# An attention and mixture-of-experts layer: expert weights loaded and split in pieces, query blocks built in quarters, two steps of the order moved

## The chip, the cores and the metric

One Trainium2 chip, all 8 cores. Each core runs the same program on its own 4 of the 32 sequences; nothing passes between cores. The time is that of the slowest core, in microseconds (us). Before the change: 306.58 us, median of 3 runs (303.36 to 306.96).

## The reference

For 32 sequences of 256 rows of 128 numbers, in float32:

```python
x = x + attn(layernorm(x))     # 16 heads of 8; score = q.k + q.rel_k[dist]; softmax; ctx = p@v + p@rel_v[dist]
                               # dist = clip(key - query, -64, 64) + 64
x = x + ffn(layernorm(x))      # logits = x@gate; the 2 largest of 8, softmax over them
                               # sum over experts e: w_e * (silu(x@w0[e]) * (x@w1[e])) @ wo[e]
```

Each of w0[e] and w1[e] is 128 x 256, each wo[e] is 256 x 128: 128 KB apiece, 1 MB for each of the three stacks.

## The kernel before

**Slots.** Four sequences (b = 0..3) are handled as 8 units u of 8 heads each. A unit is cut into 8 slots of 32 queries, so attention has 64 slots. Every engine runs a loop over `slot` (85 in all) and the order of its work is written out by hand. In each slot TensorE makes the `scores` (L488; its first matmul is L507, so L507 marks where a slot begins), then chain work, `band_transposes` (L532) and `transposes` (L521). Every fourth slot it also makes a `context` (L544). VectorE takes the row maxima (`max_of`, L950) and ScalarE the exponentials (L801). From slot 27 on (`FFN_SLOT`) one half of an expert's hidden layer (L590 to L594) is put into each slot, then its output (L606).

**The detour through memory.** The relative-position part needs a diagonal band of the probabilities. SyncE stores them to `pscr` in HBM (`store_p`, L284 to L290, one store per slot as soon as the exponentials of that slot are there). In every even slot it loads the band of the two slots before (`load_prel`, L292 to L301: four loads, after a wait for the landing of their stores). TensorE waits for that load in `band_transposes` two slots later (L539). SyncE's queue is one queue: what stands behind a waiting instruction waits too. The loads of weights and inputs are in the same queue.

**Weights.** w0 is loaded whole into `stage` (L313, 1 MB, slot 2). GpSimd splits it three slots later into a high part (L422) and a low part (L424), each one instruction over 128 x 2048. w1 goes the same way in slot 9, after a wait that w0 is split; wo is loaded in slot 20 (L319, 1 MB). `stage` is the memory of `ffn`, which the experts use from slot 27 on. In slot 1 the inputs of sequences 2 and 3 are loaded (L317).

**Chain work.** PRE, FIRST and POST (L48 to L51) give the half slot `hs` in which a step of a sequence is done. An even `hs` is done in the middle of slot hs/2, an odd one at its end, on each engine that has a part in the step. Before attention: sums and variance, `normalise` (L869, DVE, result `xn`), transpose, projection, high and low parts of q and k (`hi_parts` L731 on ScalarE, `lo_parts` L885 on VectorE, which waits for it), stacking (`STACK`), spreading (`SPREAD`, L475 and L898), values (L483 waits for the last spread to leave the bank `lx_b`). After attention: context rows, output projection, `residual` (L970), `rstd_2` on GpSimd, `normalise_2` (L982, VectorE, results `cn`, at step XS) and, in the same step XS, TensorE's transpose of them (L687), the gate.

The steps HI_LO of sequence b+2 and XS of sequence b have the same half slot: 32(b+2) - 14 = 2(16(b+1) + 4) + 10. In VectorE's chain the low parts stand ahead of the second norm (L1070 to L1078):

```python
if hs in HI_LO: lo_parts(HI_LO[hs])     # waits for ScalarE's high parts,
...                                     # which stand behind softmax(slot)
if hs in XS:    normalise_2(XS[hs])     # TensorE waits for it in the same half slot
```

**Query blocks.** `build_a2` (L355) makes, on GpSimd, the block-wise query matrix of a group of heads: one instruction over 128 x 1024 (L361), 14 times. TensorE waits for both groups at the first slot of a unit (L501).

Of the kernel before, what the change touches and what calls it, by code (L numbers as in the profile page):

```python
# [44 lines left out]

LT, LB = 1, 4

PRE = {"SUMS": -42, "NORM": -36, "ROWS_T": -31, "PROJECT": -16, "HI_LO": -14, "STACK0": -10, "STACK1": -8,  # L48
       "SPREAD0": -6, "SPREAD1": -4, "VALUES": -2, "STACK2": 0, "STACK3": 4, "SPREAD2": 6, "SPREAD3": 8}
FIRST = {("SUMS", 1): 2, ("NORM", 1): 8, ("ROWS_T", 1): 14, ("VALUES", 0): 2}  # L50
POST = {"CX0": -6, "CX1": 2, "CN_T": 4, "OUT_PROJ": 6, "XS": 10, "GATE": 12, "GE": 14, "GATE_SUM": 15, "WEIGHTS": 16}  # L51
FAR_T, FAR_P = 10, 12
LOAD_SLOT = (2, 9, 20, 1)

FFN_SLOT = 27
FILL = [1] * 48 + [2] * 8
# [31 lines left out]
def layer_program(nc, x, w_qkv, small, sel_in, ek_win, pick_in, w0, w1, wo, out):  # L88
    ctx = ExitStack()
    with ctx:  # L90
# [114 lines left out]

        s_x = [sem(f"s_xin{b}") for b in range(NB)]
        s_id, s_small, s_wqkv, s_sel, s_ekw = (sem(n) for n in ("s_id", "s_small", "s_wqkv", "s_sel", "s_ekw"))
        s_stage, s_part, s_wo_in = sem("s_stage"), sem("s_part"), sem("s_wo_in")
        s_zero, s_pmargin, s_mh, s_ekt = sem("s_zero"), sem("s_pmargin"), sem("s_mh"), sem("s_ekt")
        s_oct, s_masks, s_selr, s_sel8 = sem("s_oct"), sem("s_masks"), sem("s_selr"), sem("s_sel8")  # L210
        s_e = [sem(f"s_e{c}") for c in range(NC)]
# [34 lines left out]
        def after(stage_, b):  # L246
            return 2 * (UB * UH * (b + 1) + LB) + POST[stage_]

        SUMS, NORM, ROWS_T, PROJECT, HI_LO = ({before(k, b): b for b in range(1, NB)}
                                              for k in ("SUMS", "NORM", "ROWS_T", "PROJECT", "HI_LO"))  # L250
        STACK = {before(f"STACK{g}", b): (b, g) for b in range(NB) for g in range(4) if b > 0 or g > 1}
        SPREAD = {before(f"SPREAD{k}", b): (UB * b + k // 2, k % 2) for b in range(NB) for k in range(4)
                  if b > 0 or k > 1}
        VALUES = {before("VALUES", b): b for b in range(NB)}
        CX = {after(f"CX{c}", b): (b, c) for b in range(NB) for c in range(NC)}
        CN_T, OUT_PROJ, XS, GATE, GE, GATE_SUM, WEIGHTS = (
            {after(k, b): b for b in range(NB)}
            for k in ("CN_T", "OUT_PROJ", "XS", "GATE", "GE", "GATE_SUM", "WEIGHTS"))
        BUILD_A2 = {(before(f"STACK{g}", b) // 2 + 1, g % 2): (UB * b + g // 2, g % 2)
                    for b in range(NB) for g in range(4) if b > 0 or g > 1}  # L260
        ADD_BOUT = {max(at_ // 2 + 1, FAR_P // 2 + 1 + b): b for at_, b in NORM.items()}
# [4 lines left out]
        @block.sync  # L266
        def _(sp):
            sp.dma_start(resid[:, 0, :, :], x_v[0]).then_inc(s_x[0], 16)
            sp.dma_start(small_sb[:, 0:FIRST_COLS], small[:, 0:FIRST_COLS]).then_inc(s_id, 16)
            sp.dma_start(ek_w, ek_win).then_inc(s_ekw, 16)  # L270
            sp.dma_start(wqkv_sb[:, :], w_qkv).then_inc(s_wqkv, 16)
            sp.dma_start(sel_f, sel_in.rearrange("p g m -> p (g m)")).then_inc(s_sel, 16)
            sp.dma_start(small_sb[:, FIRST_COLS:SMALL_COLS], small[:, FIRST_COLS:SMALL_COLS]).then_inc(s_small, 16)
            sp.dma_start(resid[:, 1, :, :], x_v[1]).then_inc(s_x[1], 16)


            sp.wait_ge(s_zero, 1)
            for n in (0, 1, UH - 2, UH - 1):
                k0, k1, i0 = near(n)
                at_, width = (0, i0) if i0 else (k1 - k0, PW - (k1 - k0))  # L280
                sp.dma_start(scr_cols(n, at_, width),
                             zt[:, 0:NG * width].rearrange("p (x i) -> p x i", x=NG)).then_inc(s_pmargin, 16)

            def store_p(s):  # L284
                u, n = divmod(s, UH)
                sp.wait_ge(s_exp, NG * (s + 1))
                if u >= 1:
                    sp.wait_ge(s_pr[n // 2], u * 64)
                k0, k1, i0 = near(n)
                sp.dma_start(scr_cols(n, i0, k1 - k0), prob[:, u % 2, n, :, k0:k1]).then_inc(s_pw[n // 2], 16)  # L290

            def load_prel(v, n):  # L292

                sp.wait_ge(s_pw[n // 2], v * 32 + 32)
                if v == 0:
                    sp.wait_ge(s_pmargin, 16 * 4)
                else:
                    sp.wait_ge(s_rt_ps, (v - 1) * UH + n + 2)
                for h in range(GH):
                    sp.dma_start(prel[QS * h:QS * h + QS, n:n + 2, :, :].rearrange("p n x i -> p (n x) i"),  # L300
                                 scr_band(n, h)).then_inc(s_pr[n // 2], 16)  # L301

            for slot in range(SLOTS + 1):
                if slot < UH * NU:
                    store_p(slot)
                t = slot - 1
                if 0 <= t < UH * NU and t % 2 == 1:
                    load_prel(t // UH, t % UH - 1)
                if slot in LOAD_SLOT[0:2]:
                    i = LOAD_SLOT.index(slot)  # L310
                    if i == 1:
                        sp.wait_ge(s_part, 2)
                    sp.dma_start(stage.rearrange("p (n h) -> p n h", n=NE),  # L313
                                 (w0, w1)[i].rearrange("n e h -> e n h")).then_inc(s_stage, 16)
                if slot == LOAD_SLOT[3]:
                    for b in range(2, NB):
                        sp.dma_start(resid[:, b, :, :], x_v[b]).then_inc(s_x[b], 16)  # L317
                if slot == LOAD_SLOT[2]:
                    sp.dma_start(wo_sb[:, :, :, :], wo.rearrange("n (m p) e -> p n m e", p=P)).then_inc(s_wo_in, 16)  # L319
                for b in range(NB):  # L320
                    if slot == ACC_SLOT[NE * b + NE - 1] + 1:
                        sp.wait_ge(s_acc, NC * NE * (b + 1))
                        sp.dma_start(out_v[b], resid[:, b, :, :]).then_inc(s_out, 16)
            sp.wait_ge(s_out, 16 * NB)

        @block.gpsimd
        def _(gp_):
# [27 lines left out]
            def build_a2(u, g2):  # L355
                b, half = divmod(u, UB)
                g = 2 * half + g2
                gp_.wait_ge(s_stk[g], b + 1)
                if u >= 2:
                    gp_.wait_ge(s_s, UH * (u - 1))  # L360
                gp_.tensor_tensor(a2[:, u % 2, g2, :, :],  # L361
                                  qk[:, b % 2, g, 0, :].bitcast(F32).unsqueeze(2).to_broadcast([P, S, GH]),
                                  head4[:, :].unsqueeze(1).to_broadcast([P, S, GH]), ALU.mult).then_inc(s_a2, 1)

            def mask_far(t):

                v, n = divmod(t, UH)
                hu, i = t // HU, n % 2
                c = n // HU
                gp_.wait_ge(s_pt, t + 1)  # L370
                if hu >= 2:
                    gp_.wait_ge(s_pv, hu - 1)
                if t == 2:
                    gp_.wait_ge(s_tri, 6)
                gp_.tensor_tensor(pm[:, hu % 2, i, :, :, :], pT[:, hu % 2, n % HU, :, c, :, :],  # L375
                                  tri[:, n - 2, :].unsqueeze(1).unsqueeze(1).to_broadcast([P, NG, GH, QS]),
                                  ALU.mult).then_inc(s_pm, 1)

            gp_.wait_ge(s_mh, 1)
            rstd_1(0)  # L380
# [21 lines left out]
            for slot in range(SLOTS):  # L402
# [12 lines left out]
                    add_bout(0)  # L415
                if slot in ADD_BOUT:
                    add_bout(ADD_BOUT[slot])
                if slot - 3 in LOAD_SLOT[0:2]:
                    i = LOAD_SLOT.index(slot - 3)
                    w_hi, w_lo = (w[:, i, :, :].rearrange("p n h -> p (n h)") for w in (w01_hi, w01_lo))  # L420
                    gp_.wait_ge(s_stage, 16 * (i + 1))
                    gp_.tensor_copy(w_hi, stage).then_inc(s_part, 1)  # L422
                    gp_.wait_ge(s_part, 2 * i + 1)
                    gp_.tensor_tensor(w_lo, stage, w_hi.bitcast(F32), ALU.subtract).then_inc(s_part, 1)  # L424

        @block.tensor
        def _(pe):
# [60 lines left out]
            def scores(slot):  # L488
# [3 lines left out]
                if n == 0:  # L492
# [3 lines left out]
                    if u == 0:  # L496
                        pe.wait_ge(s_a2f[0], GH)
                        pe.wait_ge(s_a2f[1], 1)
                        pe.wait_ge(s_e[0], 8)
                    else:  # L500
                        pe.wait_ge(s_a2, NG * u)  # L501
                if slot == HU:
                    pe.wait_ge(s_e[1], 8)
                if before_on_logits(slot) is not None:
# [70 lines left out]
            def hidden(j, i):  # L575
# [3 lines left out]
                if e == 0 and i == 0:  # L579
                    pe.wait_ge(s_xw_hi, b + 1)  # L580
                    pe.wait_ge(s_xw_lo, b + 1)
                    if j == 0:
                        pe.wait_ge(s_part, 4)
                if earlier is not None:
                    pe.wait_ge((s_ag, s_ug)[i], earlier + 1)
                elif on_score_banks(j):
# [10 lines left out]
            def output(j):  # L597
                e = j % NE
                pe.wait_ge(s_ug, j + 1)
                if j == 0:  # L600
                    pe.wait_ge(s_wo_in, 16)
                else:
                    pe.wait_ge(s_acc, NC * j)
                for c in range(NC):
# [117 lines left out]
        def _(act):  # L722
# [27 lines left out]
                f(a2[:, 0, 0, :, h], PT[:, 0:S], ACT.Copy, scale=head4[:, h:h + 1]).then_inc(s_a2f[0], 1)  # L750

            def st_pre(hs):
                if hs in HI_LO:
                    hi_parts(HI_LO[hs])
                if hs in ROWS_T:
                    take_xnT(ROWS_T[hs])
                if hs in STACK:
# [93 lines left out]
        def _(dve):  # L851
# [213 lines left out]
            def chain(hs):  # L1065
                if hs in GATE_SUM:
                    gate_pair(GATE_SUM[hs])
                if hs in WEIGHTS:
                    gate_weights(WEIGHTS[hs])
                if hs in HI_LO:  # L1070
                    lo_parts(HI_LO[hs])
                if hs in NORM:
                    normalise(NORM[hs])
                if hs in SUMS:
                    sums(SUMS[hs])
                    aggregate(SUMS[hs])
                if hs in XS:
                    normalise_2(XS[hs])  # L1078
                if hs in PROJECT:
                    take_qk(PROJECT[hs])  # L1080
                if hs in VALUES:
# [107 lines left out]
```

## Time and profile before

| | us |
|---|---|
| median of 3 runs | 306.58 |
| the profiled execution | 308.22 |
| its span, slowest core (core 2) | 306.4 |
| spans of the 8 cores | 294.6 to 306.4 |
| busy in that span: TensorE matmul | 258.1 (84%) |
| VectorE | 178.1 (58%) |
| ScalarE | 144.6 (47%) |
| GpSimd | 79.3 (26%) |

The busy shares are averages over two phases: attention alone (to slot 26) and attention with experts (from slot 27). TensorE's row in the forty slices is 9 or 10 tenths nearly everywhere from the sixteenth slice on, and holds gaps before it. The granted clock of TensorE is a share of 2.4 GHz: 0.50 is its lower level, 1.2 GHz.

### The profile page before, as it was taken

What the parts mean: (1) busy time and instruction counts of PE and PEld (TensorE: products, weight loads), DVE (VectorE), ACT (ScalarE), POOL (GpSimd) and SP (SyncE); (2) the same over time, 40 slices, a digit from 0 to 9 for tenths busy, and PEclk for the clock granted to TensorE, in tenths of its full rate; (3) what the DMA queues carried; (4) which work ended last, traced back from release to release, by engine and by line L of the source; (5) the groups of instructions that cost most, each with busy time, mean ns of one, the idle gap of its engine ahead of it and who ended that gap; (6) DMA issues with size and microseconds to landing.
All of it is one profiled execution on the core that took longest, in us unless ns stands there. A gap on an engine that the chain in (4) does not pass through costs nothing.

```text
span 306.4 us, 8830 instructions; the slowest of 8 cores (294.6 to 306.4 us)
## 1 busy us (share of the span) xinstructions
PE 258.1 (84%) x3470; PEld 219.2 (72%) x3470; DVE 178.1 (58%) x422; ACT 144.6 (47%) x321; POOL 79.3 (26%) x89
## 2 busy tenths in 40 slices
PE   6586467982996739999999599999998999898894
PEld 2364356762774627888889498898887788888894
DVE  3976325469265525583565537645675654549884
ACT  2335324451463424766656436666575755422220
POOL 3534470179131200632312003432120021000000
PEclk9859859596799957999999859999999999999999
DMA  6206744552223641333333212352333333100000
GB/s 137 71 16 122 182 97 73 147 148 52 63 64 103 179 97 42 96 84 67 84 79 75 57 38 65 78 109 68 87 74 71 81 86 94 28 0 2 18 2 17
DMA packets 42472, 23.39 MB, mean 76 GB/s; under 512 B 8512, under 2 KB 41664, under 8 KB 42432
## 3 DMA queue, kind: packets, MB, share of 16 engines
q1 hardware_dynamic: 42432, 22.84, 31.5%
q8 instruction: 28, 0.46, 0.7%
q14 instruction: 12, 0.10, 0.1%
HBM read 13.19 MB, written 9.63 MB: 74 GB/s over the span
## 4 chain that ended last, share of the span: by engine, by line
PE 65%; DMA 12%; DVE 9%; issue 6%; SPq 4%; ACT 3%; POOL 0%; DVEq 0%; ACTq 0%; POOLq 0%
PE o_b L606 10%; PE pt_b L528 7%; DMA pscr<-prob 6%; PE s_b L516 6%; PE rt_b L565 5%; PE h_b L592 5%; DMA prel<-pscr 5%; PE rt_b L541 4%; PE s_b L507 4%; PE h_b L594 4%; PE h_b L593 4%; SPq L300 3%; DVE nmax L954 2%; PE rt_b L568 2%; ACT prob L801 2%
## 5 line engine op out<-in xcount | busy, mean ns | idle before, releaser
L954 DVE TENSOR_REDUCE nmax<-s_b 128x2 f32<-128x512 f32 x51 | 35.2, 690 | 55.4 <-PE s_b L516 55.3
L801 ACT ACTIVATE prob<-s_b,nmax 128x256 f32<-128x256 f32 x102 | 42.8, 470 | 39.6 <-DVE nmax L954 39.6
L375 POOL TENSOR_TENSOR pm<-pT,tri 128x256 f32<-128x256 f32 x32 | 23.4, 732 | 128.4 <-ACT pT L809 103.7
L809 ACT ACTIVATE pT<-pt_b 128x512 f32<-128x512 f32 x64 | 38.3, 599 | 27.2 <-PE pt_b L528 25.3
L528 PE MATMUL pt_b<-small_sb,prob 128*128 128x128 f32 x256 | 42.7, 294 | 0.0
L541 PE MATMUL rt_b<-small_sb,prel 128*128 128x128 f32 x128 | 27.2, 297 | 16.4 <-DMA prel<-pscr 14.7
L606 PE MATMUL o_b<-wo_sb,ffn 128*128 128x128 f32 x256 | 35.0, 281 | 3.5 <-DVE resid L1046 3.4
L361 POOL TENSOR_TENSOR a<-qk,head 128x1024 fp32r<-128x1024 f32 x14 | 26.7, 1907 | 40.4 <-ACT qk L742 40.4
L606 PEld LDWEIGHTS o_b<-wo_sb,ffn 128*128 128x128 f32 x256 | 32.1, 196 | 4.5 <-DVE ffn L1035 3.7
L528 PEld LDWEIGHTS pt_b<-small_sb,prob 128*128 128x128 f32 x256 | 33.6, 154 | 0.1
L592 PE MATMUL h_b<-xw_hi,w_hi 128*128 128x256 f32 x100 | 32.4, 324 | 0.0
L541 PEld LDWEIGHTS rt_b<-small_sb,prel 128*128 128x128 f32 x128 | 16.6, 152 | 19.1 <-issue 13.6
L507 PE MATMUL s_b<-qk,a 128*128 128x256 f32 x102 | 26.6, 345 | 3.6 <-DVE qk L948 3.0
L594 PE MATMUL h_b<-xw_hi,w_lo 128*128 128x256 f32 x100 | 28.7, 287 | 0.0
L817 ACT ACTIVATE rT<-rt_b 128x256 f32<-128x256 f32 x41 | 15.8, 384 | 27.4 <-PE rt_b L541 27.3
L593 PE MATMUL h_b<-xw_lo,w_hi 128*128 128x256 f32 x100 | 28.6, 286 | 0.0
L516 PE MATMUL s_b<-ek,a 64*32 64x72 f32 (+15 forms) x816 | 24.8, 301 | 0.0
L565 PE MATMUL rt_b<-pT,val 128*32 128x128 f32 x512 | 21.8, 290 | 2.3 <-issue 1.3
L592 PEld LDWEIGHTS h_b<-xw_hi,w_hi 128*128 128x128 f32 x100 | 19.4, 194 | 2.2 <-issue 0.7
L507 PEld LDWEIGHTS s_b<-qk,a 128*128 128x128 f32 x102 | 17.0, 210 | 4.9 <-issue 3.3
L832 ACT ACTIVATE ffn<-h_b 128x512 f32<-128x512 f32 x25 | 15.0, 599 | 11.2 <-PE h_b L594 11.2
L1046 DVE SCALAR_TENSOR_TENSOR resid<-o_b,wf,resid 128x128 f32<-128x128 f32 x64 | 19.3, 343 | 1.3 <-PE o_b L606 1.3
(155 smaller groups left out, 488.7 us busy)
## 6 DMA issues: line engine op xcount, KB each, us to landing
prel<-pscr SPq DMA_DIRECT2D x128, 64.0 KB, 2.3
pscr<-prob SPq DMA_DIRECT2D x32, 160.0 KB, 2.3
pscr<-prob SPq DMA_DIRECT2D x16, 128.0 KB, 1.8
ffn<-w SPq DMA_DIRECT2D x2, 1024.0 KB, 8.7
pscr<-prob SPq DMA_DIRECT2D x16, 96.0 KB, 1.8
resid<-x SPq DMA_DIRECT2D x4, 128.0 KB, 4.1
out<-resid SPq DMA_DIRECT2D x4, 128.0 KB, 1.9
small_sb<-small SPq DMA_DIRECT2D x1, 397.0 KB, 6.2
```

What stands on the lines that cost most here:

```text
L507: mm(o[:, g2, 0:S], a2[:, u % 2, g2, QS * n:QS * n + QS, :].rearrange("p q h -> p (q h)"), qk[:, b % 2, 2 * half + g2, 1, :], start=True, ...
L516: last = mm(o[32 * i:32 * i + 32, g2, k0:k0 + width], a1[rows, u % 2, oct_, :, :].rearrange("p q h -> p (q h)"), ek[rows, c, j0:j0 + width ...
L528: last = tr(PT[:, S * g2 + P * kc:S * g2 + P * kc + P], prob[:, v % 2, n, g2, P * kc:P * kc + P], ident)
L541: last = tr(RT[:, P * g2:P * g2 + P], prel[:, n, g2, :], ident)
L565: mm(o_of(g2, m), val[:, b % 2, kc, UH * half + GH * g2 + m, :], pT[:, k, :, g2, kc, m, :], start=(kc == 0), stop=False)
L592: mm(o_m, w01_hi[:, i, e, cols], xw_hi[:, b % 2, :], start=True, stop=False)
L593: mm(o_m, w01_hi[:, i, e, cols], xw_lo[:, b % 2, :], start=False, stop=False)
L594: last = mm(o_m, w01_lo[:, i, e, cols], xw_hi[:, b % 2, :], start=False, stop=True)
L606: last = mm(OB[:, D * c:D * c + D], act_of[j % RING][:, S * m + P * c:S * m + P * c + P], wo_sb[:, e, m, :], start=(m == 0), stop=(m == NM ...
L801: f(prob[:, u % 2, n, g2, :], logits(slot)[:, g2, 0:S], ACT.Exp, bias=nmax[:, slot % 2, g2:g2 + 1], scale=1.0).then_inc(s_exp, 1)
L809: f(pT[:, hu % 2, hp, :, :, :, :].rearrange("p x c h q -> p (x c) h q"), PT[:, :].rearrange("p (a q h) -> p a h q", a=NG * NC, h=GH), ACT. ...
L954: V.tensor_reduce(nmax[:, slot % 2, :], logits(slot)[:, :, 0:S], AX.X, ALU.max, negate=True).then_inc(s_mx, 1)
```

## The change

- The 1 MB loads of w0, w1 and wo become 8 loads of 128 KB each, one expert per slot: w0 in slots 2 to 9, w1 in slots 10 to 17 (each piece after a wait that w0's piece is split), wo in slots 18 to 25. They stand in SyncE's queue behind that slot's store and band loads.
- GpSimd splits one piece per slot, two slots after its load: 16 copies and 16 subtractions of 128 x 256 in place of 2 and 2 of 128 x 2048.
- The inputs of sequences 2 and 3 are loaded in slots 5 and 9, not both in slot 1.
- `build_a2` does each group in 4 instructions over 128 x 256; TensorE's wait counts them.
- The second norm is a step of its own, NORM_2, half a slot ahead of XS.
- HI_LO (-14) becomes HI (-13) and LO (-12).

```diff
-PRE = {..., "HI_LO": -14, ...
+PRE = {..., "HI": -13, "LO": -12, ...
-POST = {..., "XS": 10, ...
+POST = {..., "NORM_2": 9, "XS": 10, ...
-LOAD_SLOT = (2, 9, 20, 1)
+W_SLOT = (2, 10, 18)
+X_SLOT = (5, 9)
@@ SyncE
+                for i, w in enumerate((w0, w1)):
+                    e = slot - W_SLOT[i]
+                    if 0 <= e < NE:
+                        if i == 1:
+                            sp.wait_ge(s_part, 2 * (e + 1))
+                        sp.dma_start(stage[:, HID * e:HID * e + HID], w[e]).then_inc(s_stage[e], 16)
+                e = slot - W_SLOT[2]
+                if 0 <= e < NE:
+                    sp.dma_start(wo_sb[:, e, :, :], wo[e].rearrange("(m p) d -> p m d", p=P)).then_inc(s_wo_in, 16)
+                if slot in X_SLOT:
+                    b = 2 + X_SLOT.index(slot)
+                    sp.dma_start(resid[:, b, :, :], x_v[b]).then_inc(s_x[b], 16)
@@ GpSimd
+                for k in range(4):
+                    cols = slice(R * k, R * k + R)
+                    gp_.tensor_tensor(a2[:, u % 2, g2, cols, :],
+                                      qk[:, b % 2, g, 0, cols].bitcast(F32).unsqueeze(2).to_broadcast([P, R, GH]),
+                                      head4[:, :].unsqueeze(1).to_broadcast([P, R, GH]), ALU.mult).then_inc(s_a2, 1)
+            def split_weights(i, e):
+                k = NE * i + e
+                landed = stage[:, HID * e:HID * e + HID]
+                gp_.wait_ge(s_stage[e], 16 * (i + 1))
+                gp_.tensor_copy(w01_hi[:, i, e, :], landed).then_inc(s_part, 1)
+                gp_.wait_ge(s_part, 2 * k + 1)
+                gp_.tensor_tensor(w01_lo[:, i, e, :], landed, w01_hi[:, i, e, :].bitcast(F32),
+                                  ALU.subtract).then_inc(s_part, 1)
@@ TensorE
-                        pe.wait_ge(s_a2, NG * u)
+                        pe.wait_ge(s_a2, 4 * NG * u)
@@ VectorE
-                if hs in HI_LO:
-                    lo_parts(HI_LO[hs])
+                if hs in LO:
+                    lo_parts(LO[hs])
...
-                if hs in XS:
-                    normalise_2(XS[hs])
+                if hs in NORM_2:
+                    normalise_2(NORM_2[hs])
```

## Rows read from the trace of the kernel before

**Rows 1.** Waits, whole span: who waited for whom, us in total, times, longest.
```profile
PE rt_b L541 <- DMA prel<-pscr: 14.7, 7, 5.2
PE lx_b L687 <- DVE cn L986: 8.5, 3, 3.5
PE lx_b L483 <- DVE a L898: 5.6, 1, 5.6
```

**Rows 2.** Timeline, TensorE: start, us, work; slots 2, 17, 21 and 26 begin.
```profile
22.06 0.78 PE L507 MATMUL s_b<-qk,a 128*128 128x256 f32 x2
83.38 0.48 PE L507 MATMUL h_b<-qk,a 128*128 128x256 f32 x2
95.72 0.48 PE L507 MATMUL h_b<-qk,a 128*128 128x256 f32 x2
116.77 0.78 PE L507 MATMUL s_b<-qk,a 128*128 128x256 f32 x2
```

**Rows 3.** The same view of core 4; slots 16 and 24 begin.
```profile
71.71 0.78 PE L507 MATMUL s_b<-qk,a 128*128 128x256 f32 x2
92.73 0.48 PE L507 MATMUL s_b<-qk,a 128*128 128x256 f32 x2
```

**Rows 4.** Chain that ended last: start, us from issue to landing, transfer.
```profile
28.15 7.94 DMA pscr<-prob
85.89 3.72 DMA pscr<-prob
90.94 4.04 DMA prel<-pscr
98.40 5.97 DMA pscr<-prob
```

**Rows 5.** Timeline, SyncE's queue: start, us of issuing, transfer, how many.
```profile
27.68 0.43 SPq L313 DMA_DIRECT2D ffn<-w  x1
55.57 3.49 SPq L300 DMA_DIRECT2D prel<-pscr  x4
97.46 0.83 SPq L319 DMA_DIRECT2D wo_sb<-wo  x1
```

**Rows 6.** DMA issues by group: size, median us from issue to landing.
```profile
prel<-pscr SPq DMA_DIRECT2D x128, 64.0 KB, 2.3
resid<-x SPq DMA_DIRECT2D x4, 128.0 KB, 4.1
```

**Rows 7.** Timeline, VectorE and GpSimd at 67 us.
```profile
67.50 6.51 DVE L873 TENSOR_SCALAR xn<-resid,mv,rstd 128x128 f32<-128x128 f32 x2
67.57 4.51 POOL L424 TENSOR_TENSOR w_lo<-ffn,w_hi 128x2048 fp32r<-128x2048 f32 x1
```

**Rows 8.** Timeline, VectorE in slot 41.
```profile
173.26 0.69 DVE L890 TENSOR_TENSOR qk_lo<-qk,qk_hi 128x512 fp32r<-128x512 f32 x1 [1.42 <-ACT qk_hi L736]
173.87 0.60 DVE L986 TENSOR_SCALAR cn<-resid,mv,rstd 128x128 f32<-128x128 f32 x2
```

**Rows 9.** Windows: stretch, TensorE busy us (matmuls), granted clock, DMA share, GB/s.
```profile
37.00:46.00 9.00, 5.30 (x54) 0.50 0.50 98
70.00:79.00 9.00, 3.95 (x40) 0.54 0.21 42
109.00:118.00 9.00, 5.37 (x50) 0.50 0.20 49
172.00:181.00 9.00, 6.38 (x42) 0.57 0.06 17
```

**Rows 10.** GpSimd's groups: times, busy us, mean ns of one, idle before.
```profile
L361 POOL TENSOR_TENSOR a<-qk,head 128x1024 fp32r<-128x1024 f32 x14 | 26.7, 1907 | 40.4 <-ACT qk L742 40.4
L375 POOL TENSOR_TENSOR pm<-pT,tri 128x256 f32<-128x256 f32 x32 | 23.4, 732 | 128.4 <-ACT pT L809 103.7 <-PE s_b L516 24.6
L424 POOL TENSOR_TENSOR w_lo<-ffn,w_hi 128x2048 fp32r<-128x2048 f32 x2 | 9.0, 4511 | 0.2
L422 POOL CAST w_hi<-ffn 128x2048 fp32r<-128x2048 f32 x2 | 3.8, 1891 | 0.0
```

More of the change, by code:

```diff
@@ L46 @@
 LT, LB = 1, 4
-PRE = {"SUMS": -42, "NORM": -36, "ROWS_T": -31, "PROJECT": -16, "HI_LO": -14, "STACK0": -10, "STACK1": -8,
+PRE = {"SUMS": -42, "NORM": -36, "ROWS_T": -31, "PROJECT": -16, "HI": -13, "LO": -12, "STACK0": -10, "STACK1": -8,
        "SPREAD0": -6, "SPREAD1": -4, "VALUES": -2, "STACK2": 0, "STACK3": 4, "SPREAD2": 6, "SPREAD3": 8}
 FIRST = {("SUMS", 1): 2, ("NORM", 1): 8, ("ROWS_T", 1): 14, ("VALUES", 0): 2}
-POST = {"CX0": -6, "CX1": 2, "CN_T": 4, "OUT_PROJ": 6, "XS": 10, "GATE": 12, "GE": 14, "GATE_SUM": 15, "WEIGHTS": 16}
+POST = {"CX0": -6, "CX1": 2, "CN_T": 4, "OUT_PROJ": 6, "NORM_2": 9, "XS": 10, "GATE": 12, "GE": 14, "GATE_SUM": 15, "WEIGHTS": 16}
 FAR_T, FAR_P = 10, 12
-LOAD_SLOT = (2, 9, 20, 1)
+W_SLOT = (2, 10, 18)
+X_SLOT = (5, 9)
 FFN_SLOT = 27
@@ L207, in layer_program @@
         s_id, s_small, s_wqkv, s_sel, s_ekw = (sem(n) for n in ("s_id", "s_small", "s_wqkv", "s_sel", "s_ekw"))
-        s_stage, s_part, s_wo_in = sem("s_stage"), sem("s_part"), sem("s_wo_in")
+        s_stage = [sem(f"s_stage{e}") for e in range(NE)]
+        s_part, s_wo_in = sem("s_part"), sem("s_wo_in")
         s_zero, s_pmargin, s_mh, s_ekt = sem("s_zero"), sem("s_pmargin"), sem("s_mh"), sem("s_ekt")
@@ L247, in after @@
             return 2 * (UB * UH * (b + 1) + LB) + POST[stage_]
-        SUMS, NORM, ROWS_T, PROJECT, HI_LO = ({before(k, b): b for b in range(1, NB)}
-                                              for k in ("SUMS", "NORM", "ROWS_T", "PROJECT", "HI_LO"))
+        SUMS, NORM, ROWS_T, PROJECT, HI, LO = ({before(k, b): b for b in range(1, NB)}
+                                              for k in ("SUMS", "NORM", "ROWS_T", "PROJECT", "HI", "LO"))
         STACK = {before(f"STACK{g}", b): (b, g) for b in range(NB) for g in range(4) if b > 0 or g > 1}
@@ L255, in layer_program @@
         CX = {after(f"CX{c}", b): (b, c) for b in range(NB) for c in range(NC)}
-        CN_T, OUT_PROJ, XS, GATE, GE, GATE_SUM, WEIGHTS = (
+        CN_T, OUT_PROJ, NORM_2, XS, GATE, GE, GATE_SUM, WEIGHTS = (
             {after(k, b): b for b in range(NB)}
-            for k in ("CN_T", "OUT_PROJ", "XS", "GATE", "GE", "GATE_SUM", "WEIGHTS"))
+            for k in ("CN_T", "OUT_PROJ", "NORM_2", "XS", "GATE", "GE", "GATE_SUM", "WEIGHTS"))
         BUILD_A2 = {(before(f"STACK{g}", b) // 2 + 1, g % 2): (UB * b + g // 2, g % 2)
@@ L308, in _ @@
                     load_prel(t // UH, t % UH - 1)
[L309 to L319, printed above, removed]
+                for i, w in enumerate((w0, w1)):
[10 more added lines that the diff above has]
+                    sp.dma_start(resid[:, b, :, :], x_v[b]).then_inc(s_x[b], 16)
                 for b in range(NB):
@@ L360, in build_a2 @@
                     gp_.wait_ge(s_s, UH * (u - 1))
-                gp_.tensor_tensor(a2[:, u % 2, g2, :, :],
-                                  qk[:, b % 2, g, 0, :].bitcast(F32).unsqueeze(2).to_broadcast([P, S, GH]),
-                                  head4[:, :].unsqueeze(1).to_broadcast([P, S, GH]), ALU.mult).then_inc(s_a2, 1)
+                for k in range(4):
[3 more added lines that the diff above has]
+                                      head4[:, :].unsqueeze(1).to_broadcast([P, R, GH]), ALU.mult).then_inc(s_a2, 1)
             def mask_far(t):
@@ L417, in _ @@
                     add_bout(ADD_BOUT[slot])
[L418 to L424, printed above, removed]
+                for i in range(2):
+                    e = slot - 2 - W_SLOT[i]
+                    if 0 <= e < NE:
+                        split_weights(i, e)
         @block.tensor
@@ L582, in hidden @@
                     if j == 0:
-                        pe.wait_ge(s_part, 4)
+                        pe.wait_ge(s_part, 2 * 2 * NE)
                 if earlier is not None:
@@ L600, in output @@
                 if j == 0:
-                    pe.wait_ge(s_wo_in, 16)
+                    pe.wait_ge(s_wo_in, 16 * NE)
                 else:
@@ L752, in st_pre @@
             def st_pre(hs):
-                if hs in HI_LO:
-                    hi_parts(HI_LO[hs])
+                if hs in HI:
+                    hi_parts(HI[hs])
                 if hs in ROWS_T:
@@ L1069, in chain @@
                     gate_weights(WEIGHTS[hs])
-                if hs in HI_LO:
-                    lo_parts(HI_LO[hs])
+                if hs in LO:
+                    lo_parts(LO[hs])
                 if hs in NORM:
```

## The prediction

> **What bounds the kernel now.** I read the cores first: all eight lie between 294.6 and 306.4 us, so one core's trace can stand for the chip. Then the page: TensorE is busy 84% of the span, and its row in the forty slices has holes only up to slot 27 or so. The waits view [rows 1] names them, by what TensorE waited for: the band load (14.7 us in 7 waits, the longest 5.2), the second norm's `cn` (8.5 us in 3, the longest 3.5), and one wait of 5.6 us for the last spread. Together 28.8 us. The timeline [rows 2] gives the pace: slot 2 begins at 22.06, slot 26 at 116.77, so 94.7 us for 24 slots, 3.95 a slot. After slot 27 TensorE has expert work to fill with and runs nearly without gaps; what is saved before it moves everything behind it forward, one for one.
>
> Each hole has its cause in other rows:
>
> - *The 1 MB loads.* w0 is issued at 27.68 [rows 5]. The store issued right behind it needs 7.94 us to land [rows 4]; the band load waits for it, and TensorE for the band load. The wo load at 97.46 [rows 5] does the same to the store at 98.40, 5.97 us [rows 4]. Behind w1 even issuing is slow: four band loads take 3.49 us from 55.57 [rows 5].
> - *The long GpSimd instruction.* The first norm's two `xn` last 6.51 us from 67.50, beside the 4.51 us subtraction that splits w1 [rows 7] and the query block that follows it. Bare, two such instructions of the same operation and size take 0.60 [rows 8]. The spread stands behind them in VectorE's queue, and TensorE waits 5.6 us.
> - *The order at XS.* In slot 41 VectorE waits 1.42 us for ScalarE's high parts, does the low parts (0.69), and only then the norm [rows 8] for which TensorE stands still. This is in slots 25 and 41 (3.5 us each); slot 57 has no low parts and waits the rest of the 8.5, 1.5 us.
>
> **Part by part.**
>
> *Loads in pieces.* The store behind w0 should land like one that has only band loads beside it: 3.72 us [rows 4]. That saves 7.94 - 3.72 = 4.2; behind wo 5.97 - 3.72 = 2.2. For w1 I take 1.0 of the 1.7 us by which its four issues exceed 4 x 0.43 [rows 5]. Cost: 21 more DMAs on SyncE's queue (24 for 3; the two inputs are only moved) at 0.43 to 0.87 each (one issue of w0, a quarter of the 3.49) [rows 5], 9 to 18 us of issuing. They stand behind the slot's band loads, in time in which SyncE otherwise waits for exponentials; what is late next if they spill over is the next store. I charge 1.0 us on the path, with bounds of 0 and 9. A piece of 128 KB lands within 4.1 us [rows 6] and is read two slots later (5 us and more): GpSimd's wait for it delays nothing that TensorE needs within a slot. The wait of the w1 piece for its split is met six slots earlier, and the splits end in slot 19, before the experts in 27.
>
> *Splits in pieces.* Piece by arithmetic: (1.89 + 4.51)/8 = 0.80 us; by the nearest 128 x 256 instruction at most 2 x 0.73 = 1.46 [rows 10]. Sixteen make 12.8 to 23.4 us against 12.8 now, at 4 slots' idle GpSimd or more: nothing on the path, as GpSimd is busy for a quarter of the span. The gain is elsewhere: what `xn` can wait for is now one instruction of at most 0.73, not 4.51. From 5.6 us some 0.7 stay: 4.9.
>
> *Query blocks in quarters.* 1.91 us becomes between 4 x 0.48 and 4 x 0.73 = 2.9 [rows 10]; a block is built three slots or more ahead of its use, so 0 us. It cuts the same wait of VectorE's.
>
> The Trainium skill, SBUF — State Buffer, section "Who interferes with whom", says that VectorE in a two-port mode and GpSimd take a shared port pair in turn, each for a whole instruction; the trace agrees [rows 7] (6.51 us for 0.60 of work).
>
> *Second norm ahead of XS, high and low parts after.* `rstd_2` is ready over a slot before, so the norm runs at the end of slot 24, 40 and 56, where VectorE only waits for scores. Of 8.5 us I leave 0.5: 8.0. The high and low parts are needed two to three half slots later, by the stacking; their cost there is hidden by scores, 0 us (bounds 0 and 0.7 in each of three slots).
>
> *Clock.* After the holes the granted clock is at 0.50, 1.2 GHz. Four stretches [rows 9] hold 5.30 + 3.95 + 5.37 + 6.38 = 21.0 us of matmuls at about half speed, so 10.5 us too many. Where TensorE does not stand still for 3 us and more it stays up; some of it the chains through VectorE and DMA will take back, so two thirds: 7.
>
> Sum A: 4.2 + 2.2 + 1.0 + 4.9 + 8.0 + 7 - 1 = 26.3 us.
>
> **Sum B, by the pace**, as a check. How fast can slots follow one another? Slot 17 begins at 83.38, its store lands in 3.72, the load it releases in 4.04 [rows 4], and slot 21 begins at 95.72 [rows 2]: 12.34 us for 4 slots, 7.76 of it landing, 4.6 everything else. With the usual 2.3 for both [rows 6] the loop would be 9.2, 2.3 a slot: no bound. TensorE's own work is: core 4 goes from slot 16 at 71.71 to slot 24 at 92.73 [rows 3], 2.63 a slot. I take 2.9, a tenth above it, for the pieces beside it. Then 24 x (3.95 - 2.9) = 25.2; with 5.0 for slots 41 and 57 and two thirds of their 3.2 of clock, 32 us.
>
> Between 26 and 32, nearer A, I take 28. The profiled execution took 308.22 (span 306.4), 1.6 above the median of 306.58; the same terms hold for both: 280.2 for it, **279 us** for the median.
>
> **Rivals.**
>
> 1. *The traffic is only spread.* A slot carries 128 KB more for 24 slots. If every store and load then lands in the 4 us of [rows 4] or a little more, the loop is 4.6 + 2 x 4.2 = 13.0, 3.25 a slot: 24 x 0.7 = 16.8 less, plus 7 later, minus a slow issue of a piece in each slot (the 0.83 of wo's [rows 5], 24 x 0.4 = 9.6). Gain 14: 292 us. For it: stores landed in 3.7 with no weights in flight. Against it: core 4's 2.63 held in such slots.
>
> 2. *Slower: band loads queue behind pieces everywhere.* The same loop with landings as behind a bulk load, 5.97 to 7.94 [rows 4]: 4.6 + 2 x 6.5 = 17.6, 4.4 a slot. 24 x 0.45 = 10.8 us are lost there, the gains before slot 27 included; only the 5.0 of slots 41 and 57 stay. Slower by 6: 312 us. It decides from landings of (4 x 3.95 - 4.6)/2 = 5.6 us each. Against it: an eighth of a bulk load ahead costs at most an eighth of its 8 us.
>
> The Trainium skill, DMA: Bandwidth & Descriptors, "Rules for kernel authors", speaks against the change: small transfers should be joined into large ones, as each carries about 2 us of its own. Were those in series it would be an estimated 42 us for 21 more; the trace shows transfers that overlap [rows 4, 6], and it would come out as rival 2.
>
> 3. *The stalls move.* The holes of [rows 1] are filled, but the band load is late at every context slot instead, so that A's clock term and half the DMA terms fail: 26.3 - 7 - 3.7 = 15.6, 291 us. With rival 1 this is the same side.
>
> 4. *Nothing in sum*: 303 us, if the issue bound of 9 in place of 1, the clock term and all DMA terms fail together: 26.3 - 8 - 7 - 7.4 = 3.9.
>
> **Chances.** Forecast 0.72 (gains of 20 to 38: to 38 with slots at 2.63, 24 x 1.32 + 7); rivals 1 and 3 together 0.18; rival 4, 0.06; rival 2, 0.04. Two per cent is 6.1 us, about what a measurement can tell from no change. Faster by more: 0.90; within: 0.06; slower: 0.04. The range, 269 to 293, holds the forecast's own bounds and most of rivals 1 and 3.
>
> **What would show it.** `xn` at most 2 us for two; no wait of TensorE for `cn` above 1; stores in slots 2 to 25 landing in 2 to 4 us; slot 26 beginning at 87 to 98 us; the granted clock above 0.85 in that stretch; the part from slot 27 shorter by some 6 us. The forecast fails if the waits for the band load keep their 14.7 us or grow, or if SyncE's stores are issued over 1 us after their exponentials.

## The result and the profile after

284.94 us, median of 4 runs (283.73 to 288.82), against 305.69 us for the kernel before, with one more run of it taken beside these. The ratio is 0.9316, 95% interval 0.9228 to 0.9404: 7% faster, 20.7 us. Forecast were 279 us and a gain of 28. The profiled execution took 284.18 us, its span 282.3 on the slowest core, now core 7 (274.0 to 282.3). The ratios here and below leave out runs in which one half of the chip was slowed, so a median beside them can lie a little apart, and where fewer than three runs are left no ratio is given.

The profiled executions differ by more than the medians: 308.22 to 284.18, 24.0 us. That of before was slower than each of the four timed runs of its kernel, that of after lies 0.8 below its kernel's median.

The waits of TensorE in the profile after (who, for whom, us in total, times, longest), against [rows 1]:

```profile
PE rt_b L552 <- DMA prel<-pscr: 13.9, 7, 2.8
PE lx_b L453 <- DVE xn L884: 1.3, 1, 1.3
```

The second norm, 8.5 us before, is gone from the list, and so is the wait for the spread, 5.6 us. What is left of the norm is one wait of 0.63 us on this core, at the transpose of slot 25. But the band load still costs 13.9 us. Here that is the worst core; over the eight the mean fell from 12.0 to 9.4, and the longest single wait on any core from 5.3 to 3.1.

The same view of TensorE's timeline as in [rows 2] (start, us, work); slots 2 and 26 begin, and between them the norm's remaining wait; below, the wait in slot 26:

```profile
22.08 0.78 PE L518 MATMUL s_b<-qk,a 128*128 128x256 f32 x2
...
94.72 0.41 PE L698 MATMUL lx_b<-small_sb,cn 128*128 128x128 f32 x2 [0.63 <-DVE cn L997]
...
95.54 0.48 PE L518 MATMUL s_b<-qk,a 128*128 128x256 f32 x2
...
99.83 0.66 PE L552 MATMUL rt_b<-small_sb,prel 128*128 128x128 f32 x2 [2.79 <-DMA prel<-pscr]
```

73.5 us for 24 slots, 3.06 a slot, where it was 94.7 and 3.95. That core 2 was the worst of its kernel: over eight cores the 24 slots took 89.7 us before and 73.1 after, 16.6 less, and all that follows slot 26's beginning took 189.6 and 182.3, 7.3 less.

The windows (busy us of TensorE, matmuls, granted clock, DMA share, GB/s), against [rows 9]:

```profile
22.08:95.54 73.46, 59.15 (x977) 0.94 0.58 130
97.00:106.00 9.00, 6.21 (x40) 0.58 0.54 126
```

The clock is at 0.94 in the 24 slots. One stretch at the low level stays, around and behind the 2.79 us wait above. Core 7 needs 186.8 us from slot 26 on, cores 1 to 6 181.1 to 181.5. Over the eight cores the granted clock of the 24 slots rose from 0.84 to 0.92. A shorter wait can stand ahead of the low level too: on core 5 one of 2.19 us for the band load ends at 46.92, and from 48 to 52 TensorE is busy without a gap at a granted clock of 0.54.

VectorE and GpSimd where [rows 7] stood (timeline):

```profile
60.39 2.33 POOL L366 TENSOR_TENSOR a<-qk,head 128x256 fp32r<-128x256 f32 x4
60.43 1.23 DVE L884 TENSOR_SCALAR xn<-resid,mv,rstd 128x128 f32<-128x128 f32 x2
```

1.23 us for two, not 6.51. The bare pair takes 0.6, so one piece of waiting is left in it.

GpSimd's groups (times, busy us, mean ns, idle before), against [rows 10]:

```profile
L366 POOL TENSOR_TENSOR a<-qk,head 128x256 fp32r<-128x256 f32 x56 | 32.7, 615 | 29.9 <-ACT qk L753 29.9
L390 POOL TENSOR_TENSOR w_lo<-ffn,w_hi 128x256 fp32r<-128x256 f32 x16 | 11.7, 729 | 1.3
L388 POOL CAST w_hi<-ffn 128x256 fp32r<-128x256 f32 x16 | 6.4, 397 | 3.5 <-DMA ffn<-w 3.5
```

A split piece is 0.40 + 0.73 us, 18.1 for sixteen against 12.8; a query block is 4 x 0.615 = 2.46 against 1.91.

SyncE's queue in slots 17 to 20 (start, us of issuing, transfer), with the end of slot 19's exponentials on ScalarE:

```profile
71.80 0.38 SPq L292 DMA_DIRECT2D pscr<-prob  x1
...
75.03 0.84 ACT L812 ACTIVATE prob<-h_b,nmax 128x256 f32<-128x256 f32 x2 [0.38 <-DVE nmax L965]
...
75.12 1.74 SPq L302 DMA_DIRECT2D prel<-pscr  x4
76.89 0.43 SPq L319 DMA_DIRECT2D wo_sb<-wo  x1
77.42 0.41 SPq L292 DMA_DIRECT2D pscr<-prob  x1
...
81.91 1.74 SPq L302 DMA_DIRECT2D prel<-pscr  x4
```

and from the chain of waits, that store from issue to landing:

```profile
71.80 3.31 DMA pscr<-prob
```

Slot 17's store lands at 75.11; the band loads waiting for it go out at 75.12, the piece at 76.89, and only then slot 19's store, 1.55 us after its exponentials were there (75.87). This loop, store, landing, four band loads, next store, takes 5.6 us for two slots. The prediction's Sum B had followed the landings, but not that the next store queues behind them.

Over all cores, the stores of slots 2 to 25 took 3.14 us in the mean to land before and 2.80 after, but the median rose from 2.36 to 2.73: the few long landings are gone, and the ordinary one has become longer.

### The profile page after: what moved, and what is told of

Same layout as the page of the kernel before. It is cut to its first block, busy times and chain, and to the rows that moved or that the text cites. A ratio compares the mean times of both kernels' runs of the same rounds, so it can differ in the third digit from the quotient of the medians.

```text
span 282.3 us, 8920 instructions; the slowest of 8 cores (274.0 to 282.3 us)
## 1 busy us (share of the span) xinstructions
PE 249.6 (88%) x3470; PEld 212.0 (75%) x3470; DVE 174.4 (62%) x422; ACT 143.6 (51%) x321; POOL 89.2 (32%) x159
## 2 busy tenths in 40 slices
DMA packets 44345, 23.40 MB, mean 83 GB/s; under 512 B 8848, under 2 KB 44048, under 8 KB 44304
## 3 DMA queue, kind: packets, MB, share of 16 engines
q1 hardware_dynamic: 44304, 22.84, 35.2%
## 4 chain that ended last, share of the span: by engine, by line
PE 67%; DMA 13%; DVE 8%; SPq 5%; issue 3%; ACT 2%; POOL 0%; DVEq 0%; ACTq 0%; POOLq 0%
PE o_b L617 10%; PE pt_b L539 7%; DMA pscr<-prob 7%; PE s_b L527 6%; PE h_b L603 5%; DMA prel<-pscr 5%; PE rt_b L576 5%; SPq L302 4%; PE s_b L518 4%; PE rt_b L552 4%; PE h_b L605 4%; PE h_b L604 4%; PE lx_b L470 2%; PE rt_b L579 2%; DVE nmax L965 2%
## 5 line engine op out<-in xcount | busy, mean ns | idle before, releaser
L366 POOL TENSOR_TENSOR a<-qk,head 128x256 fp32r<-128x256 f32 x56 | 32.7, 615 | 29.9 <-ACT qk L753 29.9
L539 PE MATMUL pt_b<-small_sb,prob 128*128 128x128 f32 x256 | 40.8, 284 | 0.0
L552 PE MATMUL rt_b<-small_sb,prel 128*128 128x128 f32 x128 | 26.1, 287 | 13.9 <-DMA prel<-pscr 13.9
L617 PE MATMUL o_b<-wo_sb,ffn 128*128 128x128 f32 x256 | 34.2, 276 | 3.5 <-DVE resid L1057 3.4
L617 PEld LDWEIGHTS o_b<-wo_sb,ffn 128*128 128x128 f32 x256 | 31.3, 191 | 4.5 <-DVE ffn L1046 3.7
L539 PEld LDWEIGHTS pt_b<-small_sb,prob 128*128 128x128 f32 x256 | 32.0, 148 | 0.2
L552 PEld LDWEIGHTS rt_b<-small_sb,prel 128*128 128x128 f32 x128 | 15.9, 146 | 16.3 <-issue 13.0
L576 PE MATMUL rt_b<-pT,val 128*32 128x128 f32 x512 | 20.8, 280 | 2.2 <-issue 1.3
```

The source lines that it names most:

```text
L539: last = tr(PT[:, S * g2 + P * kc:S * g2 + P * kc + P], prob[:, v % 2, n, g2, P * kc:P * kc + P], ident)
L552: last = tr(RT[:, P * g2:P * g2 + P], prel[:, n, g2, :], ident)
L576: mm(o_of(g2, m), val[:, b % 2, kc, UH * half + GH * g2 + m, :], pT[:, k, :, g2, kc, m, :], start=(kc == 0), stop=False)
L617: last = mm(OB[:, D * c:D * c + D], act_of[j % RING][:, S * m + P * c:S * m + P * c + P], wo_sb[:, e, m, :], start=(m == 0), stop=(m == NM ...
```

## The experiments

**1. The order of the steps alone.**

```diff
 (kernel before)
-"HI_LO": -14   "XS": 10 with the norm in it
+"HI": -13, "LO": -12   "NORM_2": 9, "XS": 10
```

> The kernel before with the second norm at NORM_2 and the high and low parts at HI and LO; loads, splits and query blocks as before. Theory (the stalls at XS were a term of their own): the three waits for cn, 8.5 us, fall below 1.5, and the low clock behind slots 25 and 41 goes with them (some 2 us): 295 to 298 us. Rival (the band load is late behind them anyway and takes the time back in slot 25, only slots 41 and 57 count): 299 to 302 us.

294.25 us against 306.04; ratio 0.9575 (0.952 to 0.9629), 11.8 us. The waits of its slowest core:

```profile
PE rt_b L541 <- DMA prel<-pscr: 16.1, 7, 5.7
PE lx_b L483 <- DVE a L898: 5.0, 1, 5.0
```

TensorE's wait for the second norm's `cn` is gone from its list; the spread's wait is little changed (mean 5.0 for 5.9), and the band load's is longer (mean 13.3 for 12.0): a little is taken back, but the theory holds, and the gain is above what it said. More than half of all that the change brings comes from moving these steps by half a slot to a slot. Which of the moves does it, the norm half a slot ahead or the high and low parts half a slot and a slot later, the experiment does not separate.

**2. The splits in pieces alone, behind each other; and 3. the query blocks in quarters with them.**

```diff
 (kernel before; both 1 MB loads stay)
-gp_.tensor_copy(w_hi, stage); gp_.tensor_tensor(w_lo, stage, w_hi, subtract)
+for e in range(NE): copy and subtract of stage[:, 256 e : 256 e + 256]
 (3: also build_a2 in four instructions)
```

> The kernel before with its two 1 MB loads, but each loaded stack split by 8 copies and 8 subtractions of 128 x 256 in a row; nothing else changed. Theory (the two xn waited for one long GpSimd instruction): the two xn last under 2.5 us in place of 6.5, the wait of 5.6 us for the spread falls below 1.5, 299 to 301 us. Rival (the band load is the next wait there and takes half of it back): 302 to 304 us. If the same length of GpSimd work blocks xn whatever its pieces, 305 to 306.

> As the one before it, and the query blocks in quarters. Theory (a block of 1.9 us behind the splits held the second xn): 0.5 to 1 us faster than without quarters. Rival (quarters only make GpSimd longer, off the path): equal within 0.5 us.

311.07 us and 310.21 us (the latter 1.0143, 1.0073 to 1.0214) against 306.04: slower than before, both, where no case of either expectation had a time above 306. Experiment 2 has no ratio; the two of its runs that count took 308.37 and 311.01. The first part of the theory, on the waits, is right. The two `xn` took 1.18 us and the spread's wait fell to 0.5 to 0.9 us on all cores. But a new wait took its place. From experiment 2, timeline of VectorE, GpSimd and TensorE:

```profile
71.59 1.18 DVE L875 TENSOR_SCALAR xn<-resid,mv,rstd 128x128 f32<-128x128 f32 x2
...
76.90 1.89 POOL L361 TENSOR_TENSOR a<-qk,head 128x1024 fp32r<-128x1024 f32 x1
...
79.13 0.76 PE L509 MATMUL s_b<-qk,a 128*128 128x256 f32 x2 [3.97 <-POOL a L361]
```

and the waits:

```profile
PE s_b L509 <- POOL a L361: 4.0, 1, 4.0
```

Sixteen instructions in a row occupy GpSimd for 9.25 us (67.69 to 76.94), where the two long ones took 6.48 (65.60 to 72.08), in slot 12; the block for slot 16 stands behind them and is late, by 4.0 us here and 5.0 to 6.2 on the other seven cores. Before, TensorE stood in the spread's wait in that time, and the block was done when it came to slot 16. In experiment 3 the new wait is 4.6 to 6.6. So it is about as long as the old one (mean 5.6 and 6.1 for 5.9), and the splits in pieces gain nothing in one place. In the profiles the 24 slots took 91.3 and 92.0 us in the mean over the cores, against 89.7; why the slowest core lost more, 3 to 5 us, stays open. The quarters show no difference here.

**4. Loads and splits in pieces, the rest as before.**

```diff
 (kernel after)
-"HI": -13, "LO": -12, "NORM_2": 9   build_a2 in quarters
+"HI_LO": -14, norm at XS            build_a2 whole
```

> The changed kernel with the order of the steps and the whole query blocks of before: only loads and splits in pieces. Theory (the pieces save little at SyncE, because its queue runs store, landing, four band loads, piece, next store in series; the gain is mostly the xn wait): waits for the band load 8 to 14 us as before, 294 to 298 us, of which 5 are the xn wait. Rival (the pieces saved what the sum said, 7.4 us and their clock, and the miss is in the norm's term): 289 to 293 us.

298.38 us; ratio 0.974 (0.9682 to 0.9798), 7.7 us. The band load's waits are 6.9 to 12.9, mean 9.9. Two lines of its waits, slowest core:

```profile
PE lx_b L696 <- DVE cn L995: 8.5, 3, 3.5
PE lx_b L492 <- DVE a L907: 1.8, 1, 1.8
```

The first is whole, as it should be; the second has fallen from 5.6. The theory comes close in time (at most 298 said) and in the waits, and the rival, that the miss is in the norm's term, is wrong. The theory's reason, the series in SyncE's queue, is not tested by this run. 11.8 + 7.7 = 19.5 of the 20.7: within the intervals, the parts add.

**5 and 6. Bytes or issues?** Experiment 5 keeps the 24 issues and moves an eighth of the bytes; 6 keeps the bytes and doubles the issues.

```diff
 (5)
-sp.dma_start(stage[:, HID * e:HID * e + HID], w[e])
+sp.dma_start(stage[:, HID * e:HID * e + 32], w[e][:, 0:32])
 (6)
+for z in range(2): sp.dma_start(stage[:, 256 e + 128 z : + 128], w[e][:, 128 z : + 128])
 (and wo alike in both)
```

> The changed kernel with all 24 piece loads issued as they are, but each moves only an eighth of its columns (16 KB in place of 128 KB); the rest of the weights is set to zero on GpSimd before slot 0, so seven eighths of each expert's weights are left out of the computation. Theory (the missing gain is the traffic: the piece ahead of a store makes it land in 3.3 us in place of 2.3, and the band loads behind that landing are late by as much): waits for the band load fall to 5 us or less, 277 to 281 us. Rival (it is SyncE's issue time, which this leaves as it was): 284 to 286 us.

> The changed kernel with each piece loaded as two DMAs of 64 KB: the same bytes, 24 more issues on SyncE's queue. Theory (traffic, not issuing): 284 to 287 us. Rival (issue time on the path: each odd slot's store stands behind one more issue of 0.45 us, 12 times, and what follows it behind another): 290 to 296 us.

5: 283.86 us, median of 5 runs (283.54 to 285.56). There is no ratio; the two runs that count took 284.55 and 285.56, the changed kernel's three 283.73 to 285.69: no difference. (Zeroing the weights first makes its slot 2 begin 0.7 us later.) The waits for the band load are 8.3 us in the mean for 9.4. The stores do land sooner (median 2.33 us for 2.73), but my theory, that this traffic is the missing gain, falls. 6: 288.69 us, 0.9402 (0.9323 to 0.9481), 3.7 above the changed kernel's median, the waits 13.25 in the mean. The intervals of the two ratios overlap a little, but all four runs (288.21 and more) lie above three of the changed kernel's four. That is less than the rival's 290, more than nothing: some 0.15 us on the path for each of 24 more issues of 0.45. Experiment 5 keeps the number of packets with that of issues, and 6 raises both (44,304 to 46,736 on the queue; a packet is a part in which a transfer is moved), so the two do not tell the issue time from what a transfer costs in packets.

**7 and 8. Where the pieces stand.**

```diff
 (7)
-W_SLOT = (2, 10, 18)    one piece of wo a slot
+W_SLOT = (2, 10, 27)    one every second slot, output(j) waits for its own
 (8: every piece of slots s - 1 and s is issued in the odd slot s, behind its store)
```

> The changed kernel with wo's pieces in slots 27, 29, ... 41 in place of 18 to 25, each expert waiting for its own piece. Theory (pieces cost only where slots are short; from slot 27 expert work covers them): the waits for the band load in slots 18 to 27 (6 us and more on the slowest core) mostly go, 279 to 282 us. Rival (the band load is late there without pieces too, because of the four issues and two landings in series): 284 to 286 us.

> The changed kernel with both pieces of a pair of slots issued behind the odd slot's store, none between the band loads and that store. Theory (the odd store is issued up to 1.5 us late, behind the piece, and lands late beside it): 1 to 4 us faster, 281 to 284 us. Rival (256 KB then stand ahead of the even slot's store and band loads and cost as much there): 285 to 289 us.

282.65 us, 0.9205 (0.9123 to 0.9286), and 282.43 us, 0.9192 (0.9114 to 0.9269). Each is about 2.4 us below the changed kernel's median, which is inside the intervals; the band load's waits are 9.0 and 8.2 us in the mean. In 7 the wait in slot 26 is gone from core 7's timeline, and over the cores the waits in slots 18 to 27 are 2.0 us for 3.3: less, but not mostly gone, and the time lies just above that theory's range. The time of 8 lies in its theory's range. That either is faster than the changed kernel is not shown.

**9. No pieces at all.**

```diff
 (kernel after)
-all 24 sp.dma_start of w0, w1, wo
+stage and wo_sb set to zero on GpSimd before slot 0
```

> The changed kernel with none of the 24 piece loads: all expert weights are zero (set on GpSimd before slot 0) and are split as before, so the experts' results are left out; every other instruction stays. Theory (half of the missing gain is SyncE's issue time for the pieces, which an eighth of the bytes had left untouched): band load waits of 3 to 6 us per core, 278 to 281 us. Rival (the rest is the loop of SyncE's queue itself, store, landing, four band loads, next store, which is as long without pieces): 282 to 285 us.

281.68 us, 0.9162 (0.9096 to 0.9227), 3.3 below the changed kernel. This is less than the pieces cost, as the experiment adds work of its own at the start, on GpSimd (timeline, core 2):

```profile
9.54 1.80 POOL L401 MEMSET ffn<- 128x2048 f32 x1
11.29 2.08 POOL L402 MEMSET wo_sb<- 128x2048 f32 x1
```

Nothing else was added ahead of slot 2, and slot 2 begins at 24.1 us in the mean over the cores, not at 22.2. With these 2 us the pieces cost some 5 in the time of the slowest core; by the mean pace of the 24 slots they cost 1.9. The band load's waits are 7.45 us in the mean, and on the slowest core:

```profile
PE rt_b L552 <- DMA prel<-pscr: 9.4, 7, 2.3
```

Its 24 slots took 71.2 us in the mean over the cores, 2.97 a slot, for 73.1 and 3.05. The time lies in the seam of the two expectations, and without the late start it would be in the theory's; the waits are above its 3 to 6. It decides what matters: with nothing of the weights in the queue or on the wires, 2 to 5 us come, and most of the band load's wait was never the pieces'. In this profile SyncE's queue has, with no piece before it:

```profile
38.44 0.36 SPq L292 DMA_DIRECT2D pscr<-prob  x1
38.90 4.22 SPq L302 DMA_DIRECT2D prel<-pscr  x4
43.16 0.94 SPq L292 DMA_DIRECT2D pscr<-prob  x2
```

Four band loads of 64 KB take 4.22 us to issue here (4.18 and 3.40 in two more places), against 1.74 to 1.97 in most others, and two stores stand behind them. The [rows 5] of before had the same look (3.49), which I had put down to w1.

**10. Changes 7 and 8 together.**

> Both earlier changes together: wo's pieces from slot 27 on, and those of w0 and w1 in pairs behind the odd slot's store. If they act in different slots (18 to 25, and 2 to 17), their gains of about 2 us each add: 279 to 281 us. If each only lets the same core catch up before slot 27, no more than one of them: 282 to 283 us.

281.83 us, median of 6 runs (278.24 to 291.41); the ratio is 0.9103 (0.9046 to 0.9159), which is 279.1 us. By that ratio the two add, as the first case said; against 7 and 8 the intervals overlap. By ratio it is the fastest of the kernels here, and its interval does not overlap the changed kernel's (0.9228 to 0.9404). Its profile does not show where the gain lies: that execution took 282.92 us, with band load waits of 9.6 us in the mean and 73.4 us for the 24 slots, as in the changed kernel.

**11. Whole query blocks in the changed kernel.**

> The changed kernel with whole query blocks, 1.9 us each, in place of quarters. Theory (a block held xn for longer than a piece does, but off the path of the band loads): 0 to 1 us slower, 285 to 286 us. Rival (quarters cost GpSimd 6 us more and delay the splits): 283 to 284 us.

284.69 us, 0.9271 (0.922 to 0.9322): no difference from 284.94 and 0.9316. The spread's wait is 1.6 to 1.9 us on six cores, where quarters leave at most 1.0, but in the time quarters are worth nothing that can be measured here, and neither case is borne out.

**12. The pieces from GpSimd's queue.**

```diff
-sp.dma_start(stage[...], w[e])      (SyncE)
+gp_.dma_start(stage[...], w[e])     (GpSimd, behind the split of that slot; wo alike)
```

> The changed kernel with the 24 piece loads issued from GpSimd's queue in the same slots, behind the split of that slot. Theory (SyncE's issue time, not the bytes, is what the pieces cost): like the kernel without pieces, 279 to 282 us. Rival (issuing from GpSimd takes its time, and its splits, blocks and masks come late for TensorE): 285 us or more, with TensorE waiting for GpSimd's block.

289.46 us, 0.9344 (0.9277 to 0.9411): not faster than the changed kernel, and not like the kernel without pieces. GpSimd's groups show what an issue costs there (us busy, mean ns):

```profile
L432 POOL DMA_DIRECT2D ffn<-w x16 | 9.4, 588 | 0.0
L435 POOL DMA_DIRECT2D wo_sb<-wo x8 | 5.9, 744 | 0.0
```

TensorE does not wait for a block of GpSimd's, as the rival had it. The rival's 285 us or more is met, its reason is not. In the profiled execution, at 290.89 us slower than the median, the waits for the band load are 12.5 us in the mean and the stores' landings 3.09 for 2.80; by the ratios, 0.9344 and 0.9316, the kernels are the same, so no more than this is shown: taking the 24 issues off SyncE's queue does not give back what the pieces cost. That the same bytes from another queue come to lie beside the stores is a guess that was not tried.

## Why the prediction was right, and what was off

The direction, the range (269 to 293) and the mechanisms of the norm and of the long GpSimd instruction held; the gain was put 7 us too high, 28 for 20.7. Part of these 7 us is in one term, the loads in pieces; part is in how the terms were read. They come from the slowest core of one execution that was itself slower than the timed runs: its 24 slots took 94.7 us where the mean over the cores was 89.7, so one core's trace did not stand for the chip. Between the two profiled executions the gain is 24.0 us, and 24.1 in the mean over the cores. Against the 26.3 of Sum A that is near; the step from 26.3 to 28, towards Sum B, added the rest.

The mean over the cores lets each term be compared (TensorE, us):

- *Second norm ahead of XS.* 8.0 said; of the waits for `cn`, 8.5, at most one of 0.6 is left. With two thirds of half of 5.37 + 6.38 for the clock this part is 11.9; experiment 1 gave 11.8. So close a match has some luck in it: there the spread's wait fell by 0.9 and the band load's rose by 1.3, of which the sum says nothing. Behind slot 26, where only the rest of this part counts, 7.1 was said, 7.3 measured.
- *The long GpSimd instruction.* 4.9 us of wait were to go; 5.2 went (5.9 to 0.7). The prediction did not say what becomes of the time in which GpSimd works while VectorE stalls. Experiment 2 shows it: the block is next, and it costs as much if the splits stay in one place.
- *Query blocks in quarters.* 0 said; 0 measured.
- *Clock.* 7 said; TensorE is busy for 249.7 us, not 257.5, with the same matmuls: 7.8. The size is right. Its reason, that the clock stays up where TensorE does not stand still for 3 us and more, does not hold in the profile after: the low level comes with a wait of 2.79 us on core 7 and right behind one of 2.19 on core 5.
- *Loads in pieces: the term that was mis-sized.* 4.2 + 2.2 + 1.0 less a cost of 1.0, 6.4 us, were to come from it. The mean wait for the band load fell by 2.6. Loads and splits together, with 3.1 of clock, should have given 14.4 and gave 7.7 alone, 9.3 as the difference to experiment 1. The long landings did go (7.94 and 5.97 us before, and one of 7.39 behind w1 that the prediction had not seen; at most 4.55 after on the slowest core, 4.95 on any), but each of these savings was a single event. In their place every store has a piece near it: the median landing is 2.73 us for 2.36, and 2.18 with no pieces. Behind that stands the loop of the queue itself, which costs 7.45 us of waits without any piece.
- *Cost of 21 more issues.* 1.0 said. All 24 pieces cost 2 to 5 (experiment 9), 24 more transfers 3.7. The cost seems to go with the number of transfers, as an eighth of the bytes changed nothing clear. Whether it is the time of issuing on SyncE is open, as experiment 12 takes that away and gains nothing.
- *Sum B.* A pace of 2.9 was taken, "a tenth above" core 4's 2.63. Measured are 3.05 in the mean, and 2.97 without any piece. Single cores are faster (2.70 a slot on core 0 of experiment 5), but the slowest core makes the time. Why 2.63 was too good is probably in the trace of before, core 4's timeline:

```profile
69.56 1.23 PE L483 MATMUL lx_b<-wqkv_sb,xnT 128*128 128x128 f32 x4 [6.36 <-DVE a L898]
```

  The eight slots from 71.71 [rows 3] begin just behind a stall of 6.36 us, in which stores and band loads could catch up: 2.88 a slot is what the same core makes of the same slots after the change (66.44 to 89.48). That the stall is the cause was not tried. The other error is the start: 3.95 was the worst core's, 3.74 the mean.
- *Rival 1* (the traffic is spread; a gain of 14, a pace of 3.25) is as far from the measured gain as the forecast's 28, on the other side. It had the direction of the stores' landings right, and their size wrong: 2.73 us in the median, not 4, and a piece is issued in 0.43 to 0.47 in the median, not 0.83. Rival 2 did not come about. The Trainium skill, DMA: Bandwidth & Descriptors, "Rules for kernel authors", advises to join many small transfers into one large one. Here 24 transfers of 128 KB in place of three of 1 MB landed in 3.1 to 3.3 us each and cost 2 to 5 us together, far from the 42 that the prediction had worked out for transfers in series.
- *The signs named beforehand.* The pair of `xn`, slot 26 at 95.5, the clock of 0.94 and the part behind slot 26 came out as said; the stores mostly landed within 4 us, a few in up to 4.95. Two signs of failure were at hand as well: a band load wait of 13.9 us, next to the 14.7 of before, and a store issued 1.55 us after its exponentials. They belong to the term that was mis-sized.

What bounds the 24 slots now is not settled in full. In the profile after TensorE is busy for 59.2 of 73.5 us. Of the rest, the band load's waits are the largest share, and they stand at the end of the loop through SyncE's queue; how long that loop would be if band loads and stores had separate queues was not tried.

## What to carry to other kernels

A step that waits for another engine and stands ahead of one on the critical path is worth looking for first: moving steps by half a slot to a slot gave 11.8 of 20.7 us, with nothing made faster. Before cutting a long instruction to pieces, ask what used the time in which its victim stood still: split pieces in one place only moved the wait to TensorE, and gave a gain when they were spread over slots together with their loads. Where all cores do the same work, read a term on all of them and not on the slowest alone. Be wary of a pace read off a stretch that starts right behind a stall; and price a queue by its loop, with what stands behind the waiting instruction, and not by single events.

## What the runs showed of the hardware that was not expected

- Issuing a 64 KB band load from SyncE's queue takes 0.43 us in the median, but now and then 1.5 to 2.8 (1.87 the longest on the slowest core after), also with no weight transfer in flight: four took 4.22 us in experiment 9.
- The issue of a 128 KB load from GpSimd's queue occupies GpSimd for 0.59 to 0.74 us, against mostly 0.43 to 0.47 on SyncE's.
- Eight times as many bytes in the pieces (128 KB for 16 KB) lengthened the stores' median landing from 2.33 to 2.73 us, and did not clearly move the time, with the DMA engines busy for 0.58 of those slots.
- In the profile after, TensorE was busy without a gap at a granted clock of 0.50 from 100 to 106 us on core 7, behind a wait of 2.79 us, and at 0.54 from 48 to 52 us on core 5, behind one of 2.19 us.
